# Routing, statistics and tile lists of an attention and mixture-of-experts kernel, spread over the slots of its loop

## What was changed

The context and the rows (from the second group on) are copied once by ScalarE from `tt` to a new tile `wide_f`, and GpSimd makes the high and the low part from it; the low part of `hb` and the normalising of the rows (`apply_a`) go to GpSimd as well. On VectorE, statistics, routing, places and tile lists are cut into single operations which stand at different places of a slot, over two to four slots, for all groups but the last. The list is ready later, so the first tile of a phase comes 3 slots later (the last phase keeps its distance). Outside of the tail, a tile's up products stand in the middle of the slot, its tanh and its gating at the end of that slot, and the down products ahead of `transposes_a` of the next one. `kq_hi` and `kq_lo` have one buffer in place of two.

```diff
-RANK = (34, 42)
-LISTED = 43
-FIRST_TILE = 46
+RANK_AFTER, RANK_AFTER_LAST = 3, 1
+FIRST_TILE, FIRST_TILE_LAST = 49, 46
...
-        first_free = max(first_free, UNITS * gs[-1] + FIRST_TILE)
+        first_free = max(first_free, UNITS * gs[-1] + (FIRST_TILE_LAST if gs[-1] == NG - 1 else FIRST_TILE))
 # TensorE, one slot
                 scores_a(s)
                 scores_b(s - OFF_B)
                 values(s)
-                transposes_a(s - 1, s)
-                keys(s + KEYS_AHEAD)
-                output_a(s - 2)
                 for i in tiles_in(up_slot, s - 1):
                     if not in_tail[i]:
                         down(i)
                 for i in tiles_in(turn_slot, s):
                     turn(i)
+                transposes_a(s - 1, s)
+                keys(s + KEYS_AHEAD)
+                output_a(s - 2)
                 transposes_b(s - 1 - OFF_B, s)
                 misc(s)
+                for i in tiles_in(up_slot, s):
+                    if not in_tail[i]:
+                        up(i)
                 context_a(s - 1)
                 context_b(s - 1 - OFF_B)
                 extra(s)
                 for i in tiles_in(up_slot, s):
-                    up(i)
+                    if in_tail[i]:
+                        up(i)
 # ScalarE
                 for g, n in extra_in(s, "ctx"):
                     act.wait_ge(ex_done, extra_before(s) + 1)
-                    act.activation(ctx_hi[:, g % 2, :], tt[0:DE, :], ACT.Copy).then_inc(ex_hi, 1)
+                    if g == 0:
+                        act.activation(ctx_hi[:, 0, :], tt[0:DE, :], ACT.Copy).then_inc(ex_hi, 1)
+                    else:
+                        if g >= 2:
+                            act.wait_ge(wide_lo, 2 * g - 2)
+                        act.activation(wide_f[0:DE, :], tt[0:DE, :], ACT.Copy).then_inc(ex_free, 1)
...
 # GpSimd
+            def split_wide(s):
+                for kind, hi, lo, m, rows in (("ctx", ctx_hi, ctx_lo, 1, DE), ("hat", hat_hi, hat_lo, 0, P)):
+                    for g, n in extra_in(s, kind):
+                        if g == 0:
+                            continue
+                        wide = wide_f[0:rows, :] if kind == "ctx" else wide_f[:].rearrange("p (b q) -> p b q", b=NB)
+                        pool.wait_ge(ex_free, extra_no(kind, g, 0))
+                        pool.tensor_copy(hi[:, g % 2], wide).then_inc(wide_hi, 1)
+                        pool.wait_ge(wide_hi, 2 * g - m)
+                        pool.tensor_tensor(lo[:, g % 2], wide, f32(hi[:, g % 2]), ALU.subtract).then_inc(wide_lo, 1)
+                for g, n in extra_in(s, "hb"):
+                    cols = slice(2 * P * n, 2 * P * n + 2 * P)
+                    pool.wait_ge(hbh_done, HALVES * g + n + 1)
+                    pool.tensor_tensor(hb_lo[:, cols], hb_f[:, cols], f32(hb_hi[:, cols]), ALU.subtract).then_inc(hbl_done, 1)
+
+            def apply_a(s):
+                if (g := at_slot(s, X_APPLY)) is not None and g > 0:
+                    pool.wait_ge(rsa_done, g + 1)
+                    for b in range(NB):
+                        i = pool.tensor_scalar(ha[:, b, :], x_in[:, g % 2, b, :], mv_a[:, b, 0:1], rs_a[:, b:b + 1],
+                                               ALU.subtract, ALU.mult)
+                    i.then_inc(ha_done, 1)
...
                 root_2(s)
+                apply_a(s)
+                split_wide(s - 1)
                 normalise_a(s)
                 normalise_b(s - OFF_B)
 # VectorE, one slot
                 for i in tiles_in(up_slot, s - 1):
-                    gated(i)
+                    if in_tail[i]:
+                        gated(i)
                 max_a(s)
+                top_index(s, False)
+                weight_sum(s)
+                list_counts(s - 2, False)
+                list_expert(s - 3, False)
                 max_b(s - OFF_B)
                 extra(s - 1)
+                place_base(s)
+                index_f32(s, False)
+                weight_recip(s)
+                list_sums(s - 2, False, (0,))
+                list_skipped(s - 3, False)
                 pt_copy_a(s - 1)
-                if s > X_STATS:
-                    norm_next(s)
+                apply_first(s)
+                next_stats(s)
...
                 output_copy_b(s - 1 - OFF_B)
+                for i in tiles_in(up_slot, s):
+                    if not in_tail[i]:
+                        gated(i)
```

More of the change, by code:

```diff
@@ L95, in at_slot, with later, rank_slot, ranks_at @@
         return g if left == 0 and 0 <= g < NG else None
+    def later(g):
+        return 0 if g == NG - 1 else 1
+    def rank_slot(g, n):
+        return UNITS * g + GATE[n] + (RANK_AFTER_LAST if g == NG - 1 else RANK_AFTER)
+    def ranks_at(s):
+        return [(g, n) for g in range(NG) for n in range(HALVES) if rank_slot(g, n) == s]
     def tiles_in(slots, s):
@@ L106, in build @@
                     misc_items.append((s, kind, g, n))
-        for kind, rs in (("ctx", (CTX_T,)), ("hat", (HAT_T,)), ("hb", HB_T), ("gate_t", GATE_T), ("rank", RANK)):
+        for kind, rs in (("ctx", (CTX_T,)), ("hat", (HAT_T,)), ("hb", HB_T), ("gate_t", GATE_T)):
             for n, r in enumerate(rs):
@@ L110, in build @@
                     extra_items.append((s, kind, g, n))
+        extra_items += [(s, "rank", g, n) for g, n in ranks_at(s)]
     def misc_before(s):
@@ L789, in top_two @@
             def top_two(s):
-                for g, n in misc_in(s, "gate"):
+                for g, n in misc_in(s - 1, "gate"):
                     act.wait_ge(dd_done, HALVES * g + n + 1)
@@ L883, in split_qk, with x_stats @@
                 d.then_inc(qkwl_done, 1)
-            def norm_next(s):
-                if (g := at_slot(s, X_STATS)) is not None:
+            def x_stats(g, b):
+                if b == 0:
                     dve.wait_ge(x_landed, 16 * (g + 1))
-                    for b in range(NB):
[L889 to L900, removed]
+                dve.bn_stats(st_a[:, b, :], x_in[:, g % 2, b, :]).then_inc(sta_done, 1)
@@ new lines, in x_moments, with x_variance, norm_first @@
+            def x_moments(g, b):
+                dve.wait_ge(sta_done, NB * g + b + 1)
+                dve.nop(nofuse=True)
+                d = dve.bn_aggr(mv_a[:, b, :], st_a[:, b, :])
+                if b == NB - 1:
+                    d.then_inc(mva_done, 1)
+            def x_variance(g):
+                dve.wait_ge(mva_done, g + 1)
+                dve.tensor_scalar(ve_a[:], mv_a[:, :, 1], EPS, None, ALU.add).then_inc(vea_done, 1)
+            def norm_first():
+                for b in range(NB):
+                    x_stats(0, b)
+                for b in range(NB):
+                    x_moments(0, b)
+                x_variance(0)
@@ L901, in norm_next, with apply_first, next_stats @@
+            def apply_first(s):
+                if s == X_APPLY:
+                    dve.wait_ge(rsa_done, 1)
+                    for b in range(NB):
+                        d = dve.tensor_scalar(ha[:, b, :], x_in[:, 0, b, :], mv_a[:, b, 0:1], rs_a[:, b:b + 1],
                                               ALU.subtract, ALU.mult)
                     d.then_inc(ha_done, 1)
+            def next_stats(s):
+                for b in range(NB):
+                    if (g := at_slot(s, X_STATS - NB + 1 + b)) is not None and g > 0:
+                        x_stats(g, b)
@@ L904, in max_a, with next_moments, next_variance @@
+            def next_moments(s):
+                for b in range(NB):
+                    if (g := at_slot(s, X_STATS - NB + 1 + b)) is not None and g > 0:
+                        x_moments(g, b)
+            def next_variance(s):
+                if (g := at_slot(s, X_STATS)) is not None and g > 0:
+                    x_variance(g)
             def max_a(u):
@@ L953, in extra @@
             def extra(s):
[L954 to L968, removed]
+                if (0, 0) in extra_in(s, "ctx"):
+                    dve.wait_ge(ex_hi, 1)
+                    dve.tensor_tensor(ctx_lo[:, 0, :], tt[0:DE, :], f32(ctx_hi[:, 0, :]), ALU.subtract).then_inc(ex_free, 1)
+                if (0, 0) in extra_in(s, "hat"):
+                    dve.wait_ge(ex_hi, 2)
+                    dve.tensor_tensor(hat_lo[:, 0].rearrange("p b q -> p (b q)"), tt[:],
+                                      f32(hat_hi[:, 0].rearrange("p b q -> p (b q)")), ALU.subtract).then_inc(ex_free, 1)
             def output_add(u):
@@ L1020, in misc, with moments_2 @@
                     dve.bn_stats(st_2[:, b, :], y1[:, b, :]).then_inc(st2_done, 1)
+            def moments_2(s):
+                for g, b in misc_in(s, "out"):
                     dve.wait_ge(st2_done, NB * g + b + 1)
@@ L1027, in misc, with top_values @@
                                           ALU.add).then_inc(ve2_done, 1)
+            R1 = 6
+            def top_values(s):
                 for g, n in misc_in(s, "gate"):
[L1029 to L1034, removed]
[L1035 to L1069 removed]
```

(153 more changed lines are left out.)

140 lines of the change are left out of this document (76 added, 64 removed).

## The computation

```python
def reference(x, ctx_768, ...):
    x = x + xattn(layernorm(x), ctx_768, Wq, Wk, Wv, Wo, bo)     # 16 heads of 64
    x = x + ffn(layernorm(x), ...)
    return x

def ffn(x, ...):
    x = x + attention(layernorm(x, ln1), wq, wk, wv, wo, bo)     # 16 heads of 8, causal
    x = x + moe_ff(layernorm(x, ln2), gate_w, w1, w2, w3)
    return x

def moe_ff(x, gate_w, w1, w2, w3):
    scores = xf @ gate_w
    topk_scores, topk_idx = top_k(scores, 2)
    weight = sum(one_hot(topk_idx, 8) * softmax(topk_scores)[..., None], axis=1)
    h = silu(xf @ w1[e]) * (xf @ w2[e])                          # for each expert e
    return sum over e of (h @ w3[e]) * weight[e]
```

## Where the time went without the edit

| | before |
|---|---|
| median of 3 runs | 1128.02 us (1125.57 to 1128.68) |
| profiled execution | 1130.55 us, span 1128.8 us |
| TensorE matmul (PE) busy | 896.6 us, 79% |
| VectorE (DVE) busy | 765.3 us, 68% |
| ScalarE (ACT) busy | 607.8 us, 54% |
| GpSimd (POOL) busy | 544.6 us, 48% |
| chain of waits that ended last, by engine | PE 40%, DVE 24%, issue 13%, ACT 10%, POOL 7%, DMA 4% |
| of 110 us of the loop with tiles (540 to 650 us) | PE 97.35, DVE 84.99, ACT 69.16, POOL 52.84 us busy |
| of the 50 us after the last unit of "a" (900 to 950 us) | PE 25.19, DVE 27.28, ACT 12.81, POOL 29.89 us busy |

### Profiler output for the unedited kernel

The page is one execution under the profiler, slowest core; times in us unless marked ns, Lnnn a source line. Parts: engine busy times, 40 slices in busy tenths (PEclk is TensorE's granted clock), DMA queues, the critical chain, the costliest instruction groups (busy, mean ns, idle before and its releaser), DMA issues.

```text
span 1128.8 us, 23068 instructions
## 1 busy us (share of the span) xinstructions
PE 896.6 (79%) x6688; PEld 711.4 (63%) x6688; DVE 765.3 (68%) x2197; ACT 607.8 (54%) x2662; POOL 544.6 (48%) x594
## 2 busy tenths in 40 slices
PE   4998988889798888888988898879987655767552
PEld 3676766666576666677877687667766433556441
DVE  4566677777777777677777777787877664553442
ACT  3676775767576677566755676556654431310100
POOL 2236345645664664456434652477654565220232
PEclk8899999989899999799999999999999955885976
DMA  9971200310120021033423342134532313344552
GB/s 288 290 203 38 73 20 2 96 36 18 38 81 19 13 67 59 8 107 115 150 74 92 107 140 82 53 99 150 153 112 81 118 51 101 92 133 141 163 158 72
DMA packets 129580, 109.93 MB, mean 97 GB/s; under 512 B 15088, under 2 KB 115312, under 8 KB 129456
## 3 DMA queue, kind: packets, MB, share of 16 engines
q1 hardware_dynamic: 125360, 100.05, 30.3%
q0 software_dynamic: 4096, 8.40, 2.6%
HBM read 64.89 MB, written 43.52 MB: 96 GB/s over the span
## 4 chain that ended last, share of the span: by engine, by line
PE 40%; DVE 24%; issue 13%; ACT 10%; POOL 7%; DMA 4%; SPq 2%; DVEq 0%; POOLq 0%
ACT p_b L819 4%; PE ps_tt L524 4%; PE ps_px L690 4%; ACT p_a L808 3%; DVE nmax_a L908 3%; PE ps_wo L562 3%; PE ps_sa L450 3%; DVE pt_b L932 3%; DVE nmax_b L915 3%; PE ps_ob L588 3%; PE ps_tt L549 2%; PE ps_oa L575 2%; PE ps_sa L452 2%; PE ps_sa L451 2%; PE ps_ga L450 2%
## 5 line engine op out<-in xcount | busy, mean ns | idle before, releaser
L1239 POOL TENSOR_TENSOR p_a<-p_a,rden_a 128x512 f32<-128x512 f32 x128 | 133.1, 1040 | 332.7 <-DVE rden_a L938 332.5
L819 ACT ACTIVATE p_b<-ps_sb,nmax_b 128x128 f32<-128x128 f32 x512 | 182.4, 387 | 57.5 <-DVE nmax_b L915 49.4
L808 ACT ACTIVATE p_a<-ps_sa,nmax_a 128x128 f32<-128x128 f32 x512 | 180.6, 367 | 40.5 <-DVE nmax_a L908 39.4
L1246 POOL TENSOR_TENSOR p_b<-p_b,rden_b 128x512 f32<-128x512 f32 x128 | 133.1, 1040 | 71.8 <-DVE rden_b L944 71.2
L798 ACT ACTIVATE v_a<-ps_oa 128x256 f32<-128x256 f32 x128 | 49.0, 383 | 135.5 <-PE ps_oa L452 135.2
L819 ACT ACTIVATION_READ_ACCUMULATOR p_b<-ps_sb,nmax_b 128x1 f32 x512 | 116.8, 228 | 0.0
L950 DVE TENSOR_TENSOR g_lo<-ps_ga,g_hi 128x512 fp32r<-128x512 f32 x128 | 87.6, 684 | 39.5 <-ACT g_hi L827 38.7
L524 PE MATMUL ps_tt<-ident,p_a 128*128 128x128 f32 x512 | 80.4, 280 | 40.3 <-DVE ctx_lo L956 17.2
L549 PE MATMUL ps_tt<-ident,p_b 128*128 128x128 f32 x512 | 86.1, 295 | 32.1 <-DVE pt_a L924 27.7
L1331 POOL DMA_INDIRECT eg<-srt,idx x64 | 62.0, 968 | 93.7 <-DMA srt<-eo 68.3
L808 ACT ACTIVATION_READ_ACCUMULATOR p_a<-ps_sa,nmax_a 128x1 f32 x512 | 105.6, 206 | 0.0
(11 more groups left out here) (200 smaller groups left out, 2324.8 us busy)
## 6 DMA issues: line engine op xcount, KB each, us to landing
wst<-in_w_moe SPq DMA_DIRECT2D x92, 384.0 KB, 3.2
srt<-zeros SPq DMA_DIRECT2D x16, 1024.0 KB, 9.3
kqs<-kq_hi SPq DMA_DIRECT2D x32, 256.0 KB, 2.4
q_stk<-kqs SPq DMA_DIRECT2D x64, 96.0 KB
k_diag<-kqs SPq DMA_DIRECT2D x128, 48.0 KB
rows<-srt SPq DMA_DIRECT2D x92, 64.0 KB, 1.9
srt<-eo SPq DMA_DIRECT2D x92, 64.0 KB, 2.3
kqs<-kq_lo SPq DMA_DIRECT2D x32, 128.0 KB, 2.3
```

What stands on the lines that cost most here:

```text
L808: a = act.activation(p_a[:, u % 2, h, :], sa[:, tok(h)], ACT.Exp, bias=nmax_a[:, u % 2, h:h + 1], accum_out=den_a[:, u % 2, h:h + 1])
L819: a = act.activation(p_b[:, w % 2, h, :], psb[:, tok(h)], ACT.Exp, bias=nmax_b[:, w % 2, h:h + 1], accum_out=den_b[:, w % 2, h:h + 1])
L1239: pool.tensor_tensor(p_a[:, u % 2], p_a[:, u % 2], rden_a[:, u % 2, :].unsqueeze(2).to_broadcast([P, Q4, P]), ALU.mult).then_inc(pna_done, 1)
L1246: pool.tensor_tensor(p_b[:, w % 2], p_b[:, w % 2], rden_b[:, w % 2, :].unsqueeze(2).to_broadcast([P, Q4, P]), ALU.mult).then_inc(pnb_done, 1)
```

## Timing with the edit

New time over old: 0.942, so faster.

The kernel after takes 1064.1 us (median of 4 runs, 1061.25 to 1067.23), the kernel before, on the same chip, 1128.35 us. The ratio is 0.942, with a 95% interval of 0.935 to 0.948. That is 64 us less, where 28 us less were forecast.

The account below looks back on a forecast made before the run. TensorE was taken as the loop's fullest engine, so gains could come only where it stands still: 1128 - 36 - 7 + 5 + 13 - 3 = 1100 us, range 1070 to 1128 us, chance 0.78 for faster by over 0.3%.

Parts of the forecast that it names:

- The waits of the rare slots, 36 us: TensorE's loop waits for `tt`, unread by busy VectorE: 12.3 us in 220 us, up to 44 us back, 36 us counted.
- The split as the cause of its wait: Context slots, 540 to 760 us: 5.5 us waiting until VectorE reads out `tt`; one ScalarE copy was to free the bank.
- The clock, 7 us: Matmuls after the long context wait run slower, 0.68 against 0.48 us; about 1 us in each of seven slots regained.
- GpSimd's 5 us: Row operations, copies and subtractions ahead of `normalise_a`: some 7 us a group, mostly in idle time, 5 us lost in all.
- The way to the other side: GpSimd's new work delays `normalise_a` and `transposes_a`, waits return, tail longer: about 1142 us; chance 0.15 for slower by over 0.3%.
- The tail, 13 us, less 3 us in the loop: Three slots added at the end at 4.3 us each cost 13 us; three tiles leaving the loop give back about 3 us.

## Review

### Why the prediction was wrong

The way was right, the size was not: 64 us against 28 us. The main cause of the gain is that blocks of VectorE's queue no longer stand ahead of the operations that TensorE waits for. The largest was the routing: spread alone in the old kernel, it brings 24 us, and put back alone into the new one, it costs 23.6 us. The splits of context and rows (16.5 us when put back alone), the tile's products with their gating (16.0 us) and the tile lists (9.3 us) are the others; with all four put back, the kernel takes 1134.8 us, 0.8% more than the old one.

In what follows the loop is the part from the first to the last scores of "a", 819 us before and 751 us after.

- **The waits of the rare slots, 36 us.** The prediction held that TensorE stands still mostly in the rare slots, behind a VectorE busy with maxima, gating and routing, and added up its waits for the shared bank `tt` there (context, rows, ranks). The place and the cause were right: the two slots of a group behind a gate's product took 72 us each over the 8 groups, and slots without a block 44 to 50 us. The step that failed is the sum. In the loop the waits that it counted are 38.6 us before and 6.5 us after, 32 us less, near the 36 us that it put down. It put at nothing the waits behind the same blocks that carry other names. TensorE's wait for the copy of the transposes of "a", the largest in total of the whole loop, fell from 26.9 to 9.1 us, that for the copy of "b" from 10.4 to 5.1 us. Already in the stretch from which it took its 12.3 us, 540 to 760 us, the same list held 4.3 us for the copy of "a", 3.8 us for that of "b" and 2.3 us for the gating. In all TensorE's idle time in the loop fell by 46.7 us, where 36 less 5 were forecast.
- **The split as the cause of its wait.** Between a third and a half of the context's wait was the queue's: with the routing alone spread it fell from 17.2 to 11.3 us, and with the splits alone put back into the new kernel it is 9.2 us. So part of the 36 us came near by luck: a wait was put down to the operation that ended it, not to what stood before that in its queue. The Trainium skill ("PSUM — Partial Sum Buffer", Engine vs sequencer instructions) says that the queues of ScalarE, VectorE and GpSimd are strictly first in, first out. The trace agrees: a maximum whose scores were there at 510.24 us began at 513.28 us, behind the routing, the statistics and the gating.
- **The tile's products were priced at nothing.** With them alone put back into the new kernel, gating and tanh included, it took 1080.1 us, 16 us more. The waits that return are for VectorE: 4.3 us for the copy of "a", 5.6 us for that of "b", 4.9 us for the ranks. That the gating ahead of the maxima is what delays these is read from the waits; it was not tried apart from the products.
- **The clock, 7 us.** Products do run slower behind waits, but the size was too small. The mean granted clock in the loop was 0.96 before and 0.98 after; with a low level of 0.5 that is an estimated 66 and 30 us at the low level, worth some 18 us. TensorE's busy time fell by 21.3 us. An estimated 5.8 us of that are three tiles that left the loop (products of 1.05 + 0.61 + 0.27 us each); the other 15.5 us fit the same products at a higher clock. The prediction counted one wait a group ahead of slow products, the context's, but the clock fell behind others too, as behind a wait of 1.40 us for the copy of "a". Spreading the routing alone shows it as well: of the 21 us that the old kernel's loop got shorter, 9 us were TensorE's idle time and an estimated 8 us the clock.
- **GpSimd's 5 us.** The work was priced rightly (four rows, two copies and two subtractions took 48.6 us in seven groups, 7 us each), though the low part of `hb`, 11.7 us, was left out. The way to the other side that the prediction feared, a late `normalise_a`, did not come: TensorE's wait for `p_a` is 0.8 us in the loop, where it was 0.7 us. But the wait for the rows to be routed (`nrm`) grew from 7.9 to 19.4 us, and with the four large parts put back it stays at 19.8 us, so it belongs to the rest of the change. The trace points to the later ranks, whose cost the prediction saw in the tail alone: the scatters of the routed rows, about 1 us each on GpSimd, come three slots later than before, and two of them now stand in its queue at the end of the slot just ahead of these rows. At 679.67 us GpSimd begins two scatters, goes on to roots and rows almost without a gap, ends the last row at 687.09 us, and TensorE has waited 2.24 us. No run tried this apart.
- **The tail, 13 us, less 3 us in the loop.** A tile's slot at the end does take 4.3 us, but with three tiles more the last stretch grew by 8 us only, the rest of "b" became 4 us shorter, and so what comes after the loop grew by 4 us. The three tiles in the loop were worth an estimated 5.8 us.

So the 36 us that the forecast missed are 15.7 us of TensorE's waits (46.7 against 31), 11.3 us of its busy time (21.3 against 7 + 3) and 9 us of the tail (4 against 13). The sum of what was measured, 46.7 + 21.3 - 4 = 64 us, agrees with the 63.6 us between the two profiled spans.

### What to carry to other kernels

A chain of short dependent operations in an ordered queue can cost most of its length, also when its engine is only three quarters busy (606.8 of 819 us here): a routing took 2.4 to 3.3 us in one block, and each of the twelve in the loop cost about 2 us of the kernel's time. Spread it, one step between two operations that others wait for. To price this beforehand, sum up all waits of the full engine in the slots of the block, whatever name ended them; better still, compare the length of those slots with that of a plain one. Here 72 against some 45 us in two places of the group showed 54 us before anything was changed, and these two places gave back 44 us.

### What the runs showed of the hardware

The granted clock fell in the middle of a busy loop, behind two short waits. In the kernel before, in and right behind a slot in which a routing begins (stretch, us, busy time and count of PE, PEld, DVE, ACT and POOL, granted clock, DMA share and GB/s):

```profile
510.00:513.00 3.00, 2.65 (x18) 2.18 (x16) 2.59 (x17) 1.22 (x3) 0.36 (x2) 1.00 0.08 22
517.00:519.00 2.00, 2.00 (x21) 1.06 (x20) 1.10 (x3) 1.45 (x3) 2.00 (x4) 0.50 0.00 0
```

Between them TensorE waited 0.76 us for `gm` and 1.40 us for `pt_a`; then it was busy without a gap at 0.5 of full speed, that is 1.2 in place of 2.4 GHz. The eight products of "a" with its values took 0.66 us at 507.20 us, ahead of the waits, and 1.12 us at 517.27 us, behind them. So these waits were followed by a second loss, products at half speed. Not every wait is: at 703.03 us the transposes of "a" ended a wait of 1.31 us, and the product of the keys behind them, at 703.41 us, took its usual 0.48 us.

And the move to GpSimd was not one to one: the low part of the context took 1.28 us there (a 96x512 subtraction), where VectorE took 0.70 us.
